# Waits of the Pool's products, the pitch of the value tiles and the order of the mask matmuls in a graph-attention kernel

## The edit

There are three parts. In the preparation Pool's products for t of the quarters 1 to 3 wait until VectorE has centred all four quarters, and its products for s wait until t is made, behind one more part of the loads; the square root takes its scale and its epsilon itself, and VectorE's reciprocal and sums are ordered around it; the sums of the products of VectorE's own quarters precede those of Pool's. The values of a chunk of columns stand 288 bytes apart where they stood 260 bytes apart. In `add_unit` a row tile takes both masks of column half 0 and then both of half 1, where it took both halves of one mask and then both of the other.

```diff
+VAL_PITCH = 144
-CONSTS = 4
+CONSTS = 5
...
-        val1 = sb("val1", [NC, 2 * W], F16)
-        val2 = sb("val2", [NC, 2 * W], F16)
+        val1 = sb("val1", [NC, VAL_PITCH], F16)
+        val2 = sb("val2", [NC, VAL_PITCH], F16)
...
             prods(0)
             load(0, 1)
+            pool.wait_ge(centred, QUARTERS)
             prods(1)
             prods(2)
             prods(3)
             load(0, 2)
+            load(0, 3)
+            pool.wait_ge(t_ready, 1)
             prods_s(0)
             prods_s(1)
-            load(0, 3)
             load(0, 4)
...
-            act.wait_ge(var_ready, 1)
-            act.activation(std[:], var[:], ACT.Sqrt).then_inc(std_ready, 1)
+            act.wait_ge(var_read, QUARTERS)
+            act.activation(std[:], var[:], ACT.Sqrt, bias=eps[:, 0:1], scale=1.0 / D).then_inc(std_ready, 1)
...
             def add_unit(b, u):
                 r = u % MASK_RING
-                for idx in range(2 * TILES):
-                    k, m = idx // 2, idx % 2
...
+                for k in range(TILES):
                     for c in range(PAIR):
-                        ins = pe.matmul(acc[:, bank, o:o + 2 * W], mask[:, k * P:(k + 1) * P, c],
-                                        (val1, val2)[m][:, u * PAIR + c, :],
...
+                        for m in range(2):
+                            idx = k * 2 + m
...
+                            ins = pe.matmul(acc[:, bank, o:o + 2 * W], mask[:, k * P:(k + 1) * P, c],
+                                            (val1, val2)[m][:, u * PAIR + c, 0:2 * W],
...
-            v.wait_ge(var_read, QUARTERS)
-            v.tensor_scalar(var[:], var[:], 1.0 / D, EPS, ALU.mult, ALU.add).then_inc(var_ready, 1)
+            v.wait_ge(std_ready, 1)
+            v.reciprocal(quo[:], std[:]).then_inc(var_ready, 1)
...
-            for q in range(QUARTERS - 1):
+            for q in range(2):
                 dots(t_raw, prod_t, prod_t_ready, q)
             v.wait_ge(var_ready, 1)
-            v.wait_ge(std_ready, 1)
-            link(v.reciprocal(quo[:], std[:]))
+            link(v.tensor_scalar(var[:], var[:], 1.0 / D, EPS, ALU.mult, ALU.add))
             link(times(quo[:], quo[:], var[:], 0.5))
             link(v.scalar_tensor_tensor(out=quo[:], in0=std[:], scalar=0.5, in1=quo[:], op0=ALU.mult, op1=ALU.add))
             link(v.reciprocal(rstd[:], quo[:]))
-            link(dots(t_raw, prod_t, prod_t_ready, QUARTERS - 1))
+            dots(t_raw, prod_t, prod_t_ready, 2)
+            link(dots(t_raw, prod_t, prod_t_ready, 3))
...
             own_prod(2)
+            own_prod(3)
             v.wait_ge(ext_turned, 1)
...
-            own_prod(3)
...
+            own_dots(2)
+            own_dots(3)
             dots(s_raw, prod, prod_s_ready, 0)
-            dots(s_raw, prod, prod_s_ready, 1)
-            own_dots(2)
-            link(own_dots(3))
+            link(dots(s_raw, prod, prod_s_ready, 1))
```

More of the change, by code:

```diff
@@ L129, in gat_layer @@
         low = sb("low", [1])
+        eps = sb("eps", [1])
         ones = sb("ones", [P])
@@ L760, in add_pair @@
                                 ins = pe.matmul(acc[:, bank, o:o + 2 * W], mask[:, q, k, :, c],
-                                                (val1, val2)[m][:, (v * SUB + q) * PAIR + c, :],
+                                                (val1, val2)[m][:, (v * SUB + q) * PAIR + c, 0:2 * W],
                                                 start=v == 0 and q == 0 and c == 0 and idx % PER_BANK == 0,
@@ L768, in add_unit @@
                 r = u % MASK_RING
-                for idx in range(2 * TILES):
-                    k, m = idx // 2, idx % 2
[L771 to L775, removed]
-                    for c in range(PAIR):
-                        ins = pe.matmul(acc[:, bank, o:o + 2 * W], mask[:, k * P:(k + 1) * P, c],
-                                        (val1, val2)[m][:, u * PAIR + c, :],
[L779 to L782, removed]
+                for k in range(TILES):
+                    for c in range(PAIR):
+                        for m in range(2):
+                            idx = k * 2 + m
+                            bank, o = idx // PER_BANK, idx % PER_BANK * 2 * W
+                            if u == 0 and c == 0 and o == 0:
+                                pe.wait_ge(drained, b * BANKS + bank + 1)
+                            mask = masks[:, r, m].bitcast(F8).rearrange("p (i c) -> p i c", c=PAIR)
+                            ins = pe.matmul(acc[:, bank, o:o + 2 * W], mask[:, k * P:(k + 1) * P, c],
+                                            (val1, val2)[m][:, u * PAIR + c, 0:2 * W],
+                                            start=u == 0 and c == 0 and o == 0,
+                                            stop=u == UNITS - 1 and c == PAIR - 1, skip_group_check=True)
+                            if u == UNITS - 1 and c == PAIR - 1 and idx % PER_BANK == PER_BANK - 1:
+                                ins.then_inc(bank_done, 1)
                 ins.then_inc(used, 1)
@@ L864, in _ @@
             v.memset(low[:], LOW).then_inc(consts_set, 1)
+            v.memset(eps[:], EPS).then_inc(consts_set, 1)
             link(v.memset(seen[:], 0))
```

## What the kernel has to compute

```python
def reference(x, adj, L0_gnn_a):        # x 8192 x 64 f32, adj 8192 x 8192 int32 of 0 and 1
    h = jnp.maximum(_layernorm(x, axis=-1), 0.0)
    wh1 = h @ a[:D, :]                  # D = 64; called s in the kernel
    wh2 = h @ a[D:, :]                  # called t in the kernel
    e = wh1 + wh2.T
    e = jnp.where(e > 0, e, 0.2 * e)
    scores = jnp.where(adj > 0, e, -9e15)
    attention = softmax(scores, axis=1)
    return x + relu(attention @ h)
```

## Baseline

| | us |
|---|---|
| time, median of 3 runs | 685.52 (684.19 to 685.69) |
| the profiled execution's own time | 687.0 |
| its span | 685.1 |
| PE busy (matmuls) | 611.6, 89% of the span |
| ACT busy | 569.9, 83% |
| DVE busy | 554.8, 81% |
| POOL busy | 328.5, 48% |
| chain that ended last: PE | 77% of the span |
| chain that ended last: DVE | 15% of the span |

### One profiled run, no edit

The page is one execution under the profiler, slowest core; times in us unless marked ns, Lnnn a source line. Parts: engine busy times, 40 slices in busy tenths (PEclk is TensorE's granted clock), DMA queues, the critical chain, the costliest instruction groups (busy, mean ns, idle before and its releaser), DMA issues.

```text
span 685.1 us, 23499 instructions
## 1 busy us (share of the span) xinstructions
PE 611.6 (89%) x10438; PEld 607.2 (89%) x10438; DVE 554.8 (81%) x915; ACT 569.9 (83%) x583; POOL 328.5 (48%) x366
## 2 busy tenths in 40 slices
PE   0129989999999999999999999999998999989993
PEld 0018989999999999999999999999998999989993
DVE  7989898888787888887788779887776687868885
ACT  4239899899897998799788998799799987799940
POOL 6859995299425553264336433364335532321002
PEclk9999999999999999999999999999999999999997
DMA  8999999999999999999999999999999999999940
GB/s 174 102 106 107 96 107 107 107 107 107 108 107 107 118 107 107 118 107 107 118 107 107 107 107 118 107 106 108 117 107 107 107 107 118 107 107 107 117 46 19
DMA packets 72264, 72.93 MB, mean 106 GB/s; under 512 B 4320, under 2 KB 70240, under 8 KB 72160
## 3 DMA queue, kind: packets, MB, share of 16 engines
q0 software_dynamic: 69632, 67.13, 104.3%
q1 hardware_dynamic: 2528, 4.26, 1.8%
HBM read 270.60 MB, written 2.10 MB: 398 GB/s over the span
## 4 chain that ended last, share of the span: by engine, by line
PE 77%; DVE 15%; ACT 4%; issue 2%; DMA 1%; POOL 0%; DVEq 0%; ACTq 0%; POOLq 0%
PE acc L777 46%; PE acc L760 15%; PE turned L723 11%; PE turned L736 4%; ACT work L666 3%; DVE seen L986 2%; DVE work L982 2%; DVE work L981 2%; DVE h L869 2%; PE turned L796 1%; DVE mean L868 1%; DVE var L873 1%; DVE t_raw L879 1%; DMA x_all<-in_x 1%; DVE big L228 1%
## 5 line engine op out<-in xcount | busy, mean ns | idle before, releaser
L666 ACT ACTIVATE work<-s_row,t 128x1024 int8<-128x1024 f32 x448 | 469.3, 1152 | 25.2 <-DVE work L982 25.0
L777 PE MATMUL acc<-val,work 128*128 128x130 f16 x6144 | 387.2, 220 | 0.3 <-ACT last L689 0.3
L777 PEld LDWEIGHTS acc<-val,work 128*128 128x128 fp8e5 x6144 | 362.9, 97 | 0.6 <-ACT last L689 0.4
L463 POOL DMA_DIRECT2D edges<-in_adj x256 | 185.0, 737 | 249.9 <-PE turned L723 182.8
L981 DVE TENSOR_TENSOR work<-turned,work 128x512 int32<-128x512 int32 x224 | 153.8, 686 | 64.1 <-PE turned L723 37.1
L986 DVE TENSOR_TENSOR seen<-turned,seen 128x512 int32<-128x512 int32 x256 | 174.6, 682 | 0.0
L982 DVE SCALAR_TENSOR_TENSOR work<-work,turned 128x512 int32<-128x512 int32 x224 | 151.4, 676 | 0.0
L723 PE MATMUL turned<-ident_b,edges 128*128 128x128 bf16 x1536 | 117.9, 220 | 37.1 <-DMA edges<-in_adj 21.7
L723 PEld LDWEIGHTS turned<-ident_b,edges 128*128 128x128 bf16 x1536 | 97.7, 114 | 39.6 <-issue 33.3
L760 PE MATMUL acc<-val,work 128*128 128x130 f16 x2048 | 132.2, 222 | 0.0
L760 PEld LDWEIGHTS acc<-val,work 128*128 128x128 fp8e5 x2048 | 124.4, 99 | 0.0
(11 more groups left out here) (116 smaller groups left out, 216.0 us busy)
## 6 DMA issues: line engine op xcount, KB each, us to landing
edges<-in_adj POOLq DMA_DIRECT2D x256, 256.0 KB, 52.2
x_all<-in_x SPq DMA_DIRECT2D x4, 512.0 KB, 5.6
out<-last SPq DMA_DIRECT2D x7, 256.0 KB, 6.1
out<-last SPq DMA_DIRECT2D x1, 160.0 KB, 2.9
out<-last SPq DMA_DIRECT2D x1, 96.0 KB, 2.1
a_b<-in_L_gnn_a SPq DMA_DIRECT2D x1, 64.0 KB, 5.8
```

The costliest lines, as they stand in the source:

```text
L463: pool.dma_start(edges[:, v, g], adj_rows[:, b, g * PAIR:(g + 1) * PAIR, v * SCOLS:(v + 1) * SCOLS]).then_inc(pair_in[v][g], 16)
L666: ins = act.activation(side[:, :, c], s_row[:, b % 2], ACT.Sign, bias=t[:, chunk:chunk + 1], scale=1.0)
L777: ins = pe.matmul(acc[:, bank, o:o + 2 * W], mask[:, k * P:(k + 1) * P, c], (val1, val2)[m][:, u * PAIR + c, :], start=u == 0 and c == 0 a ...
```

## A guess before measuring

Preparation, then TensorE, set the end beside the adjacency stream; likeliest 3 us from preparation and 5 us from matmuls make 8 us, capped by the stream near 4 to 5 us: 680.8 us, 8 times in 10 between 677.5 and 684.0.

## Measured

The edit hardly moved the run time (-0.41%).

The changed kernel takes 683.01 us (median of 9 runs, 681.68 to 683.50), the kernel before beside it 685.61 us. The ratio is 0.9959, 95% interval 0.9947 to 0.9970: 2.6 us, or 0.4%, faster. The two profiled executions differ by more, since that of the changed kernel (681.68 us, span 679.6) is the fastest of its runs and that of the kernel before (687.0 us) one of its slowest.

What follows compares the result with a forecast made beforehand.

Steps and rivals of the forecast that it cites:

- The cap: End of the adjacency stream: last bytes land between 660 and 665 us, needed at 667.48 us, capping the gain near 4 to 5 us.
- The preparation: VectorE chain before the matmuls: t near 27.3 us instead of 34.66, first matmul 1.5 to 6.5 us earlier, likeliest 3.
- The last centring: In the preparation: centring the last quarter falls from 6.37 us towards 1.22 us, with the wait 5.2 us less.
- the feared second collision: In the preparation: Pool's s products start at about 28.4 us, 0.6 us into VectorE's own product, worth up to 5 us.
- The matmuls: TensorE's units: the new order saves about 0.8 ns from each of 6144 matmuls, 5 us; the pitch counts as nothing.
- The other side: Tail's 96 matmuls: last units wait on the stream, TensorE's clock falls, some 4 us more, 687 us; chance of slower 0.04.

## Review

### Why the prediction was right in direction and too high in gain

The prediction said faster, 680.8 us, within 677.5 to 684.0; the kernel took 683.01 us, so 4.7 us of gain were forecast and 2.6 us measured.

**The main cause of the outcome.** The change saves 9 to 10 us of compute, and the adjacency stream lets 2.6 us of it through. With each transfer from the second block on cut to half of its columns, the kernel before took 685.51 us and the changed kernel 675.49 us; with the full transfers 685.61 and 683.01 us. In the changed kernel the last four units' edges of the blocks by rows landed at 499.1 us and were used at 499.4 us, and the last of all landed at 661.8 us and was used at 661.9 us.

**The cap was seen, but taken too wide.** The prediction took the limit from the end of the stream, where the kernel before's trace had 4.0 us to spare, and put the gain at 4 to 5 us. This is the term of the sum that was mis-sized, in two ways. A tighter place lies at about 500 us, at the end of the six blocks by rows: there the part in question landed at 500.7 us and was used at 502.0 us, 1.3 us to spare. What TensorE wins beyond that ahead of it is lost in waiting. With the new order of the matmuls alone TensorE was 3.4 us ahead at unit 146 and 0.3 us ahead at unit 192, and the time was 684.66 against 684.61 us. Against the changed kernel with halved transfers, the changed kernel was 4.3 us late at unit 192 (508.42 against 504.12 us) and 7.4 us at the last transposes, about 1.55 us of that by a fall of the clock. And the 4.0 us at the end were those of an execution of 687.0 us, in which TensorE's clock fell to 1.2 GHz twice, at about 1.55 us each; an estimate from these numbers leaves 0.9 us where it doesn't fall. Only what the 288-byte pitch saves in the last two blocks comes after the tight place, 64 units of 0.05 us, 3.2 us, and there the end of the stream takes its part: with the pitch alone the last transposes start 0.1 us behind the last landing. The lead at the end of one execution didn't show this; the landings of every part set against their first use do.

**The preparation: the steps as summed, the gain smaller.** The last centring fell from 6.37 to 1.22 us as forecast, t came at 26.80 us (forecast 27.3), and the feared second collision came: Pool's products for s began at 28.29 us (forecast 28.4), and VectorE's two own products took 7.74 us. So the first unit came 1.55 us earlier, at the low end of the 1.5 to 6.5 us and under the 3 us held likeliest. That it wasn't more didn't matter for the time: with Pool's products for s held back behind VectorE's own, so that they no longer collide, the units started 3.6 us earlier still, and the time was 682.43 us beside a kernel before of 684.61, the same ratio (0.9955 against 0.9959).

**The matmuls: size right, reason wrong, and the pitch was missed.** The prediction gave the whole gain of a row matmul to the order, because neighbours would no longer add into the same place of PSUM, about 5 us, and counted the pitch as nothing. The new order alone does bring a unit by rows from 2.01 to 1.98 us, and with the transfers halved it is worth 4.5 us (681.02 against 685.51), so that the size came out, by luck. But the pitch alone, with the old order and the same neighbours, does as much by rows, and brings the units by pairs from 2.03 to 1.98 us as well. So the reason given is refuted. The trace of the kernel before spoke against it already; from one matmul's start to the next, in ns, mean over the units (a mask's two matmuls of a row tile add into the same place of PSUM):
```
                              within one mask,     on to the
                              same place of PSUM   next place     mean
before, by rows               55.9                 59.6           57.7
changed kernel, by rows                                           56.7
pitch alone, by rows          56.6                 56.8           56.7
```
The short step is the one between neighbours on the same place. That units at different offsets took the same 2.01 us was read as "the pitch costs nothing"; it showed only that all units paid the same. The two parts don't add by rows: each alone takes the unit to 1.98 us, and so do both. The pitch's part by pairs, and a sum of 8 us of compute where 9 to 10 were measured, made the forecast too small; the cap, taken too wide, made it too large, and it was the cap that decided.

The Trainium skill, in the page "TensorE: Matmul & The Clock Gate", section "Wait — 56ns, not 53.3ns?", gives a matmul its columns at 2.4 GHz and about 2.5 ns more; for 130 columns that is an estimate of 56.7 ns. The trace agrees after the change (56.7 ns), and shows 1.0 ns more than this estimate by rows before it.

**The other side didn't come.** The fear was that TensorE's clock falls while the last units wait for the stream, for some 4 us more. TensorE did wait for the stream late in the run, at most 1.2 us at a time, but in the traced execution its granted clock stayed at 1.00 in those stretches, and the last 96 matmuls took 5.60 us where they had taken 5.78. The clock did fall to 0.50 behind a wait of 2.31 us for VectorE at 522 us, as in the kernel before.

### What to carry to other kernels

Where a transfer stream runs at a nearly constant pace beside the compute, set the landing of every part against its first use, not only the last: the smallest of these leads caps what a faster engine can bring ahead of that point, here 1.3 us at 73% of the run. See first whether the traced execution is a typical one: here two falls of the clock stood in the lead at the end. When such a lead is close to zero, the next gain lies in the stream's bytes or its gaps, and work on the engines only pays behind the narrow place. Two parts of a change that each shorten the same instruction may not add, so each is to be measured alone.

### What the hardware showed that was not expected

- The pitch of the moving operand's rows matters for TensorE though each matmul reads the same 260 contiguous bytes: at 260 bytes a matmul of 130 columns took 57.7 ns by rows and 58.5 ns by pairs, at 288 bytes 56.7 ns in both. At 260 bytes another order of the same matmuls came down to 56.9 ns by rows (57.6 and 56.1 in turn). Which access causes the excess was not found.
- VectorE's product, recorded from 27.46 us, was over at 34.06 us, 1.1 us behind Pool's two products (28.29 to 32.98 us), though it began 0.83 us ahead of them; the kernel before has the same with 0.61 us. VectorE's sums over one tile ran beside Pool's products at their usual 1.2 us. Even a 2x2 product of VectorE took 2.22 us when it fell beside a Pool product.
- The Trainium skill, in the page "SBUF — State Buffer", section "SBUF: two separate sides", has VectorE operations with two inputs in SBUF and GpSimd operations that read SBUF share a pair of ports, which goes whole to whichever starts first. That one blocks the other fully agrees with the 7.74 us; that the first one wins does not, by the recorded starts, and the measurement decides, with the reserve that starts on POOL are rough.
- In the blocks by pairs TensorE's granted clock fell from 1.00 to 0.50 behind waits of about 2 us for VectorE in some executions and not in others: after 2.00 and 1.91 us in the kernel before, after 2.31 but not after 2.14 us in the changed kernel, after neither 2.25 nor 2.14 us with the pitch alone.
